# Pairwise products of 24 fields: another order of the pairs

**Profiler page.** The page is one execution under the profiler, slowest core; times in us unless marked ns, Lnnn a source line. Parts: engine busy times, 40 slices in busy tenths (PEclk is TensorE's granted clock), DMA queues, the critical chain, the costliest instruction groups (busy, mean ns, idle before and its releaser), DMA issues.

```text
span 816.5 us, 9245 instructions
## 1 busy us (share of the span) xinstructions
PE 770.3 (94%) x3312; PEld 621.6 (76%) x3312; DVE 678.4 (83%) x581; ACT 147.5 (18%) x385; POOL 240.7 (29%) x361
## 2 busy tenths in 40 slices
PE   6999999999998999899989999999999999999995
PEld 4778788887776777677767877888778788787884
DVE  3999789988786979696969869899799798896995
ACT  3542221122110121111102111121110210212110
POOL 4884343333131322231313122131221411312210
PEclk9999999999999999999999999999999999999998
DMA  8999999999999999999999999999999999999997
GB/s 348 431 428 426 431 426 425 430 427 427 427 432 428 427 428 426 420 425 417 404 416 379 411 405 385 424 408 417 394 409 425 414 411 411 419 419 392 409 425 324
DMA packets 46845, 337.47 MB, mean 413 GB/s; under 512 B 5200, under 2 KB 5200, under 8 KB 15056
## 3 DMA queue, kind: packets, MB, share of 16 engines
q1 hardware_dynamic: 34272, 297.55, 87.1%
q10 hardware_dynamic: 12528, 39.33, 12.5%
HBM read 47.45 MB, written 289.41 MB: 413 GB/s over the span
## 4 chain that ended last, share of the span: by engine, by line
PE 50%; DMA 35%; DVE 10%; issue 2%; POOL 2%; ACT 0%; DVEq 0%; POOLq 0%
DMA out_dram<-pages 35%; PE prod_ps L265 17%; PE prod_ps L267 17%; PE prod_ps L266 17%; DVE pages L361 9%; POOL x_lo L229 1%; DVE x_lo L337 1%; DMA pages<-x_dram 0%; POOL w_lo L221 0%; DVE pages L366 0%; ACT x_hi L306 0%; DVEq L139 0%; POOLq L220 0%
## 5 line engine op out<-in xcount | busy, mean ns | idle before, releaser
L361 DVE TENSOR_TENSOR pages<-prod_ps,pages 128x1024 f32<-128x1024 f32 x550 | 646.6, 1218 | 113.7 <-DMA out_dram<-pages 90.0
L265 PE MATMUL prod_ps<-x_hi,w_hi 128*128 128x512 f32 x1104 | 437.3, 396 | 37.4 <-DVE pages L361 15.9
L267 PE MATMUL prod_ps<-x_hi,w_lo 128*128 128x512 f32 x1104 | 432.6, 392 | 0.0
L266 PE MATMUL prod_ps<-x_lo,w_hi 128*128 128x512 f32 x1104 | 432.4, 392 | 0.0
L221 POOL TENSOR_TENSOR w_lo<-w_sb,w_hi 128x128 fp32r<-128x128 f32 x276 | 132.3, 482 | 521.6 <-ACT w_hi L293 509.7
L265 PEld LDWEIGHTS prod_ps<-x_hi,w_hi 128*128 128x128 f32 x1104 | 208.7, 189 | 100.0 <-issue 34.4
L267 PEld LDWEIGHTS prod_ps<-x_hi,w_lo 128*128 128x128 f32 x1104 | 208.7, 189 | 44.4
L266 PEld LDWEIGHTS prod_ps<-x_lo,w_hi 128*128 128x128 f32 x1104 | 209.1, 189 | 41.4
L293 ACT CAST w_hi<-w_sb 128x128 fp32r<-128x128 f32 x276 | 81.4, 299 | 616.4 <-PE prod_ps L267 603.5
L229 POOL TENSOR_TENSOR x_lo<-pages,x_hi 128x512 fp32r<-128x512 f32 x81 | 109.6, 1356 | 32.5 <-ACT x_hi L306 30.3
L306 ACT CAST x_hi<-pages 128x512 fp32r<-128x512 f32 x108 | 66.6, 621 | 29.8 <-PE prod_ps L267 15.2
## 6 DMA issues: line engine op xcount, KB each, us to landing
out_dram<-pages SPq DMA_DIRECT2D x167, 1024.0 KB, 9.5
out_dram<-pages SPq DMA_DIRECT2D x54, 2048.0 KB, 19.2
pages<-x_dram ACTq DMA_DIRECT2D x21, 1024.0 KB, 12.0
w_sb<-w_dram ACTq DMA_DIRECT2D x66, 256.0 KB, 9.7
pages<-x_dram SPq DMA_DIRECT2D x6, 1024.0 KB, 13.0
pages<-x_dram SPq DMA_DIRECT2D x4, 256.0 KB, 4.1
out_dram<-pages SPq DMA_DIRECT2D x4, 256.0 KB, 7.1
w_sb<-w_dram SPq DMA_DIRECT2D x3, 256.0 KB, 7.6
```

The costliest lines, as they stand in the source:

```text
L265: nc.tensor.matmul(prods[:, cols(b)], hi[:], x_hi[g % X_SLOTS][:], start=True, stop=False)
L266: nc.tensor.matmul(prods[:, cols(b)], hi[:], x_lo[g % X_SLOTS][:], start=False, stop=False)
L267: nc.tensor.matmul(prods[:, cols(b)], lo[:], x_hi[g % X_SLOTS][:], start=False, stop=True).then_inc(prod_ready, 1)
L361: nc.vector.tensor_tensor(page[k][:, half], prod_ps[q % 2][:, half], src[:, half], ALU.mult).then_inc(piece_done, 1)
```

**Starting point.**

| What | Value |
|---|---|
| device time, median of 3 | 818.65 us (818.63 to 819.86) |
| the profiled execution | 818.45 us, span 816.5 us |
| TensorE busy | 770.3 us (94%), 3312 matmuls |
| VectorE busy | 678.4 us (83%) |
| DMA moved | 337.47 MB, mean 413 GB/s |
| chain that ended last | PE 50%, DMA 35% (stores to out_dram 35%), DVE 10% |

**Computes.**

```python
pairs = np.array(list(itertools.combinations(range(F), 2)), dtype=np.int32)
pi, pj = (pairs[:, 0], pairs[:, 1])
xi = x[:, pi, :]            # x: (2048, 24, 128)
xj = x[:, pj, :]
p = jnp.einsum('bpe,pef->bpf', xi, W) * xj    # W: (276, 128, 128)
```

**Patch.** Another order of the rows. The seven fields 17 to 23 are coupled with one another first (21 pairs); then fields 2, 1 and 0 with one another and with those seven (24 pairs); then the fields 16 down to 3, each with the seven and with those of 4 to 16 above it (189 pairs); then fields 2, 1 and 0 are loaded a second time and coupled with 3 to 16 (42 pairs). A field's load is issued ten pairs ahead rather than eight; a field takes a page that has been free for six pairs, if there is one; and pairs may be joined up to the last six rather than up to the last row. 184 pairs are joined; before, 54 stores of two pairs stood for 108.

```diff
--- before.py
+++ after.py
@@ -8,7 +8,9 @@
 BLOCK = 512
 HALF = 1024
 PAGES = 24
-STREAMED = 5
+
+TWICE = 3
+EARLY = 7
 X_SLOTS = 5
 W_CHUNK = 4
 W_SLOTS = 3
@@ -16,10 +18,13 @@
 
 POOL_BLOCKS = (0, 1, 3)
 DVE_BLOCK = 2
-X_AHEAD = 8
+X_AHEAD = 10
 
 ENOUGH_FREE = 8
 
+RESTED = 6
+SINGLE_AT_END = 6
+
 
 class Plan:
 
@@ -27,32 +32,36 @@
 
 
 
+
+
     def __init__(self, fields):
-        s = STREAMED
-        rows = [(i, list(range(i + 1, s))) for i in range(s - 1)]
-        rows += [(i, list(range(max(i + 1, s), fields))) for i in range(fields - 2, -1, -1)]
+        twice, early, between = range(TWICE), range(fields - EARLY, fields), range(TWICE, fields - EARLY)
+        rows = [(i, list(early)[i - fields + EARLY + 1:], 1) for i in reversed(early[:-1])]
+        rows += [(i, list(twice)[i + 1:] + list(early), 1) for i in reversed(twice)]
+        rows += [(i, list(early) + list(range(i + 1, fields - EARLY)), 1) for i in reversed(between)]
+        rows += [(i, list(between), 2) for i in reversed(twice)]
         self.rows = rows
-        self.pairs = [(i, j) for i, js in rows for j in js]
+        self.pairs = [(i, j) for i, js, _ in rows for j in js]
         assert sorted(self.pairs) == [(i, j) for i in range(fields) for j in range(i + 1, fields)]
         self.row_of, self.first, self.last = [], [], []
-        for r, (_, js) in enumerate(rows):
+        for r, (_, js, _) in enumerate(rows):
             self.first.append(len(self.row_of))
             self.row_of += [r] * len(js)
             self.last.append(len(self.row_of) - 1)
 
         n = len(self.pairs)
+
         end_of_use = {}
         for q, (i, j) in enumerate(self.pairs):
-            end_of_use[j] = q
-
+            end_of_use[j, 1] = q
+        for r, (i, _, nth) in enumerate(rows):
+            end_of_use[i, nth] = max(self.first[r], end_of_use.get((i, nth), 0))
 
 
         loads = [[] for _ in range(n + 1)]
-        loads[0] += [(f, 1) for f in range(s)] + [(fields - 1, 1), (fields - 2, 1)]
-        for r in range(s, len(rows)):
-            i = rows[r][0]
-            if i != s - 1:
-                loads[self.first[r] - X_AHEAD].append((i, 2 if i < s else 1))
+        loads[0] += [(fields - 2, 1), (fields - 1, 1)]
+        for r, (i, _, nth) in enumerate(rows[1:], 1):
+            loads[max(0, self.first[r] - X_AHEAD)].append((i, nth))
         self.loads = loads
 
 
@@ -62,45 +71,45 @@
         self.page_stores = []
 
         stores, last_store = [0] * PAGES, [None] * PAGES
-        gone, freed = {}, {}
+        gone, freed, free_since = {}, {}, [-RESTED] * PAGES
         self.load_after, self.load_freed, self.piece_after = {}, {}, []
 
         def take(k):
             free.remove(k)
             return k
 
-        def for_field():
-            alone = [k for k in free if k ^ 1 not in free]
-            return take((alone or free)[0])
+        def for_field(q):
+            rested = [k for k in free if q - free_since[k] >= RESTED]
+            alone = [k for k in rested if k ^ 1 not in free]
+            return take((alone or rested or free)[0])
+
+        def put_back(k, q):
+            free.append(k)
+            free_since[k] = q
 
         for q in range(n):
             if q:
                 for page in gone.pop(q - 1, ()):
-                    free.append(page)
+                    put_back(page, q)
                     freed[page] = q
                 if not self.joined[q - 1]:
-                    free.append(self.piece_page[q - 1])
+                    put_back(self.piece_page[q - 1], q)
                 elif q % 2 == 0:
-                    free += self.piece_page[q - 2:q]
+                    for page in self.piece_page[q - 2:q]:
+                        put_back(page, q)
             for f, nth in loads[q]:
-                page = for_field()
+                page = for_field(q)
                 self.field_page[f, nth] = page
                 self.load_after[f, nth] = last_store[page]
                 self.load_freed[f, nth] = freed.pop(page, 0)
-                if f >= s:
-                    at = end_of_use[f]
-                else:
-
-                    splits = [self.first[r] for r, (i, _) in enumerate(rows) if i == f]
-                    at = splits[-1] if nth == 2 or f == s - 1 else max(splits[0], end_of_use.get(f, 0))
-                gone.setdefault(at, []).append(page)
+                gone.setdefault(end_of_use[f, nth], []).append(page)
             if q % 2 and self.joined[q - 1]:
                 page = self.piece_page[q - 1] + 1
                 self.joined.append(True)
             else:
                 low = [k for k in free if k % 2 == 0 and k + 1 in free]
                 enough = len(free) >= ENOUGH_FREE and low != []
-                self.joined.append(enough and q % 2 == 0 and q + 1 < self.first[-1])
+                self.joined.append(enough and q % 2 == 0 and q + 1 < n - SINGLE_AT_END)
                 page = take(low[0]) if self.joined[q] else take(free[0])
                 if self.joined[q]:
                     take(page + 1)
@@ -116,8 +125,7 @@
 
     def row_load(self, r):
 
-        i = self.rows[r][0]
-        return (i, 2 if r > STREAMED - 1 and i < STREAMED - 1 else 1)
+        return (self.rows[r][0], self.rows[r][2])
 
     def loaded(self, f, nth):
 
@@ -338,7 +346,8 @@
                                         x_hi[g % X_SLOTS][:].bitcast(f32), ALU.subtract).then_inc(x_split_dve, 1)
 
             split_x(0, DVE_BLOCK)
-            landed = set()
+
+            landed = {plan.rows[0][0]}
             for q in range(PAIRS):
                 r = plan.row_of[q]
                 if r + 1 < ROWS and q == plan.last[r]:
```

**Effect.** The edit hardly moved the run time (+0.34%).

The changed kernel takes 821.72 us (median of 6 runs, 820.72 to 823.59); the kernel before takes 819.2 us beside it (6 runs, 818.63 to 819.9). The ratio is 1.0034, 95% interval 1.0021 to 1.0047: slower by 0.34%, where 805 us had been forecast. The profiled execution took 821.57 us with a span of 819.8 us (before: 818.45 and 816.5).

The account below looks back on a forecast made before the run. Transfers and TensorE were taken to bound the kernel at nearly one level. First 20 us, last 37 us, 241 to 254 us for 86 tight pairs and 502 us for the rest gave 800 to 813, plus about 2; forecast 805, range 797 to 814.

Parts of the forecast that it names:

- Stores of single products: From 400 us on, pairs stored singly with few pages free: 397 to 415 GB/s, against 428 where stores are coupled.
- the room for pages: Few pages are free from 400 us on; seven early fields come free in the last long row, giving 42 pairs room.
- the late stretch: Kernel before, from 400 us on: DMA just as busy at 397 to 415 GB/s, pairs at 2.95 and 2.80 us.
- The sum: Whole changed kernel, added up by parts: 800 to 813 us of span, and about 2 more in device time.
- 215 MB: Bytes remaining outside the start, the end and the 86 pairs stored singly: at 428 GB/s in 502 us.
- the first 20 us: Start of the kernel: moves 6.9 MB, as in the kernel before.
- the last 37 us: End of the kernel: moves 13.5 MB, as in the kernel before.
- The 86 tight pairs: Single pairs in the rows with 16 to 20 pairs: 2.80 to 2.95 us each, 241 to 254 us, 101 MB.
- the lower half: Lean within 800 to 813 us, since coupled stretches feed the tight one with a shorter backlog.
- The strongest way to the other side: Coupled stores hold two pages 19.2 us; some 14 rows each lose 2 us of TensorE, 828 us; slower had chance 0.07.
- the lowest sum: Whole kernel: lower end, 800 us, of the 800 to 813 us of span.

**Why the prediction was wrong.**

The main cause of the outcome: joining stores (one store for two finished products), the lever of the change, is worth little here, 1.2 us between two runs and some 3 us by an estimate that sets the start aside, and the new order loses more than it wins elsewhere, in three places. It loses 5 us at the start, 3 us where joining begins again, and 8.6 us in the 86 pairs stored singly between (the tight stretch, pairs 134 to 219 in both orders), which take 254.8 us where they took 246.2. The first two are shown by runs. At the second place a joined store waits for one of its two pages; with only that wait taken away the kernel took 818.81 us. With the first six rows turned round, the longest first, which removes both losses, it took 813.71 us, 0.64% faster than the kernel before; as changed it took 821.72 us. With no store joined at all it took 820.05 us. The third loss is measured, but its cause is open: both mended kernels keep it (254.9 and 254.7 us).

Step by step:

**Stores of single products were taken to move 397 to 415 GB/s where coupled ones move 428, so that coupling 184 pairs would raise the rate. This step failed.** With every store single, the roomy stretch from 100 to 200 us moved 423 GB/s, against 428 with joined stores, and TensorE made 443 and 442 matmuls in it. The last 56 pairs took 152.6 us both with that one wait taken away and stores joined as planned, and with none joined; before, the last 56 took 157.4 us. So it is not the coupling that wins there; the room for pages, which the prediction named beside the single stores, fits. The gain was counted by the pairs that are coupled. Part of the low rate of the late stretch is TensorE's pace: a pair brings 1.049 MB of product and 0.066 MB of matrix, and 1.114 MB in 2.73 us are 408 GB/s; with a field's load in every row of 19 pairs they are 428. The kernel before shows the first case in the row of field 5 (first line), in which no field has to be loaded, and the second in those of fields 3 to 1 (second line):

```profile
491.00:540.00 49.00, 48.72 (x215) 40.02 (x214) 43.67 (x39) 7.34 (x21) 11.73 (x21) 1.00 0.99 405
593.00:755.00 162.00, 157.48 (x685) 127.66 (x684) 137.74 (x118) 23.79 (x70) 38.71 (x67) 1.00 1.01 413
```

215 matmuls in 49 us are 2.73 us a pair, with single stores and 405 GB/s: TensorE was the limit, and coupling had nothing to win there. In the three rows behind it a pair took 2.84 us, so 6 us in 162 were to be had, and from 400 to 500 us 2.95 us (407 matmuls), so some 7 us in 100; those are waits, not pace. The DMA share of 0.99 to 1.01 at 405 and at 428 GB/s alike says that this share does not tell a limit from a pace.

In the Trainium skill, "Perfetto Trace Analysis", section "Identifying the Most-Contended Engine", DMA is to be judged by HBM utilization, the use made of HBM's bandwidth, and not by its occupancy, which is called misleading with 16 engines; the two rows above agree as to the occupancy. The Trainium skill, "DMA: Bandwidth & Descriptors", section "Measured", gives 78% of peak for a load of 1 MB from HBM and 97% for one of 16 MB. Carried over to stores, that would let larger ones gain much; here, with several stores of 1 MB queued, they reached 423 of 428 GB/s, and for them the measurement decides.

**The sum had 215 MB go at 428 GB/s in 502 us, outside the first 20 us, the last 37 us and the tight stretch. This term failed.** Those parts moved some 212.5 MB, for which 428 GB/s would need 497 us, and took 508. The parts before and behind the tight stretch, and the tight stretch between them, in the changed kernel:

```profile
20.00:40.00 20.00, 19.97 (x85) 15.80 (x84) 17.56 (x16) 6.59 (x15) 11.48 (x14) 0.98 0.81 315
40.00:397.30 357.30, 348.40 (x1506) 284.84 (x1505) 306.15 (x265) 70.81 (x180) 116.00 (x167) 0.98 1.01 427
397.30:652.10 254.80, 240.78 (x1033) 192.95 (x1032) 209.35 (x179) 37.82 (x106) 61.11 (x101) 0.99 0.99 404
652.10:782.80 130.70, 130.18 (x574) 107.30 (x573) 117.34 (x100) 21.54 (x60) 34.75 (x57) 1.00 0.98 410
```

Two holes that the sum put at nothing make nearly all of the difference: 5.3 us from 20 to 40 us, and 5.5 us behind 652 us, where a joined store waited for one of its pages; the kernel without that wait was 2.9 us faster. With both holes removed by the turned rows, the same parts took 500 us.

**The first 20 us were taken to run "as now".** They moved what they moved before (346 GB/s in both), but the stretch behind them was left out. The new order begins with rows of one, two and three pairs, each of which waits for its field and its split. From 15 to 20 us, first in the changed kernel and then with the first six rows turned round:

```profile
15.00:20.00 5.00, 3.50 (x9) 2.55 (x10) 4.04 (x4) 1.74 (x4) 5.00 (x5) 0.76 1.00 415
```

```profile
15.00:20.00 5.00, 5.00 (x24) 4.13 (x23) 4.62 (x4) 0.60 (x2) 0.92 (x2) 1.00 1.02 417
```

9 matmuls instead of 24. With the initial loads done and few products made, the DMA then had little to store: 315 GB/s from 20 to 40 us, 20 us x (428 - 315) / 428 = 5.3 us of transfers lost. Joining is in part to blame, as a joined store has to wait for two products: with no store joined the same 20 us moved 352 GB/s. The kernel with the rows turned round was 5.1 us faster than the one with only the joined store's wait taken away.

**"The 86 tight pairs take 241 to 254 us", and a lean to the lower half.** They took 254.8 us, at the upper edge, 2.96 us a pair where 2.80 to 2.95 had been counted; the forecast of 805 us leaves them 244 (805 less 2 us outside the span, 20, 37 and 502). Neither hole explains this, since the pairs keep 254.7 us when both are gone. It is why even that kernel, at 813.71 us, ends 8.7 us above the forecast.

**The last 37 us were taken to move 13.5 MB.** They moved 14.0 MB, so this term held. TensorE runs at full pace from 680 us, makes more than the DMA moves, and leaves a backlog: the drain behind the last matmul grew from 8.8 to 14.3 us, which is more than the 2.3 us by which TensorE ended earlier.

**The strongest way to the other side** was that joined stores hold pages for longer and TensorE loses 2 us at every row's turn, 828 us. These 28 us were put on the lowest sum, 800 us; on the forecast they would give 833. A joined store did wait for a page once, rather than at 14 turns, and it cost 2.9 us.

What stays open: why the 86 single pairs take 8.6 us more than before, and in them why the rows of fields 6 to 4 lose some 4 us each, while those of fields 3 to 1 in the kernel before lost 2 to 3 us. In the former the load takes a page out of the rotation for good, in the latter it takes one that a finished field has left shortly before; that fits, but it was not tried.

**What to carry to other kernels.**

Before a low transfer rate is called a loss, divide the bytes of one unit of work by the pace of the engine that makes it: here 1.114 MB in 2.73 us are 408 GB/s, and a stretch at 405 was at TensorE's limit already. Where transfers and compute are within a few per cent of one another over the whole kernel, as here, a hole in the transfers is not made up: look at a new order first at its start (the longest row first, so that loads and products overlap) and where it changes its mode. Look also at what the change does to the stretch that it is not meant to touch: the pairs stored singly in both orders lost the most here, 8.6 us. A store that needs two buffers must not take one whose last store is still on its way, since the finished half then waits too.

**What the runs showed of the hardware.**

Queued stores of 1 MB and of 2 MB differ little in rate: 423 against 427 to 428 GB/s, from 100 to 200 us and from 680 to 780 us of the same order of pairs. In the transfer records of the trace an 8 KB packet takes 309 ns and a 16 KB packet 611 ns (medians), which is the same 1%.

TensorE's granted clock fell to 0.76 of full speed, as a mean, between 15 and 20 us in the changed kernel; there TensorE was busy 3.50 of 5 us and had waited for split fields; some matmuls there followed one another at 0.43 us instead of 0.23, which is the lower level of 1.2 GHz. With the first six rows in the opposite order TensorE was busy all of that window and the clock was 1.00.
